# Nine late pieces of a node copy: all behind the edge layer, in runs of one row

## The diff under test

All nine late pieces (16 to 24) are issued behind the edge layer's last step, and each is split in runs of one row instead of five. The first 16 pieces stay as they are, and so does ScalarE's wait for them in step 21.

```diff
 def copy_piece(act, A, K, S, n):
-    y, x = (A[name][n * S.piece:(n + 1) * S.piece, :].rearrange("(c e j) f -> e c (j f)", e=16, j=5) for name in ("y", "x"))
+    run = 5 if n < S.first_pieces else 1
+    y, x = (A[name][n * S.piece:(n + 1) * S.piece, :].rearrange("(c e j) f -> e c (j f)", e=16, j=run) for name in ("y", "x"))
     act.dma_start(y, x).then_inc(K.copied, 16)
...
-        def later(k):
-
-            first = S.first_pieces + k - EB + 4
-            return range(first, first + 1)
...
             if k == EB - 4:
                 act.wait_ge(K.copied, 16 * S.first_pieces)
-            if EB - 4 <= k:
-                for n in later(k):
-                    copy_piece(act, A, K, S, n)
...
     def _(act):
-        for n in range(S.first_pieces + 5, S.EB):
+        for n in range(S.first_pieces, S.EB):
             copy_piece(act, A, K, S, n)
```

## The computation

```python
edge_feat = gelu((x[src] + edge_attr) @ W_pre + b_pre) * bases
aggr = segment_sum(edge_feat, dst, num_segments=N)
y = x + aggr                                   # x is copied to y, then sums are added
h = maximum(_bn(y @ W1 + b1, g1, be1), 0.0)    # layer 1
h = maximum(_bn(h @ W2 + b2, g2, be2), 0.0)    # layer 2
x = layernorm(x + y + h)
# a second graph network over relation types, with gates and an MLP, follows; then
x = layernorm(x + L1_gnn_ref(x, src, dst, edge_type_2, ...))
```

## Where the time went without the edit

| | us |
|---|---|
| median of three runs | 1966.46 |
| the three runs | 1960.60 to 1967.27 |
| the profiled execution | 1966.01 |
| its span | 1964.1 |
| TensorE busy | 1665.9 (85%) |
| VectorE busy | 1598.1 (81%) |
| ScalarE busy | 1283.5 (65%) |
| GpSimd busy | 1170.7 (60%) |

### Its profile

One profiled execution on the slowest core, in us unless ns is written; L12 is line 12 of the kernel. 1 busy time (PEld: TensorE's weight loads), 2 busy tenths in 40 slices (PEclk: granted clock), 3 DMA queues, 4 the chain that ended last, 5 costly groups with the idle time before them and its releaser, 6 DMA issues. The chain is left out here.

```text
span 1964.1 us, 25761 instructions
## 1 busy us (share of the span) xinstructions
PE 1665.9 (85%) x7871; PEld 1283.3 (65%) x7871; DVE 1598.1 (81%) x2355; ACT 1283.5 (65%) x1789; POOL 1170.7 (60%) x1274
## 2 busy tenths in 40 slices
PE   4577579999998999998666676645999999999996
PEld 3465458888887888885333333324888888888885
DVE  4668546776767988987999999994888888888886
ACT  2334336665656989896888888872666666666664
POOL 7448346676776834433555555557777577765553
PEclk9789889999999999999999999987999999999998
DMA  9999999999997999974999999964665522322111
GB/s 347 342 347 412 343 359 349 339 340 336 340 275 155 241 370 392 366 251 162 357 360 361 372 388 356 363 237 127 166 171 140 147 91 91 91 82 74 57 50 37
DMA packets 185832, 500.08 MB, mean 255 GB/s; under 512 B 26163, under 2 KB 79313, under 8 KB 185440
## 3 DMA queue, kind: packets, MB, share of 16 engines
q1 hardware_dynamic: 128160, 373.62, 52.1%
q0 software_dynamic: 47136, 73.62, 16.6%
q10 hardware_dynamic: 10400, 51.20, 6.9%
HBM read 320.80 MB, written 233.11 MB: 282 GB/s over the span
## 5 line engine op out<-in xcount | busy, mean ns | idle before, releaser
L611 POOL DMA_INDIRECT scratch_y<-sums,k_target x196 | 313.6, 1600 | 160.2 <-issue 67.3
L1090 PEld LDWEIGHTS d_pN<-k_ident,d_r 128*128 128x128 f32 x784 | 91.4, 142 | 255.1 <-ACT d_r L1110 188.4
L1121 ACT ACTIVATE d_o<-d_u,d_free 128x256 f32<-128x256 f32 x392 | 203.5, 590 | 70.9 <-POOL d_free L1158 70.8
L1090 PE MATMUL d_pN<-k_ident,d_r 128*128 128x128 f32 x784 | 121.6, 278 | 125.3 <-DVE d_u L1184 120.1
L1094 PE MATMUL d_pN<-d_y,d_free 128*128 128x512 f32 x392 | 203.2, 600 | 0.8 <-DMA d_y<-scratch_y 0.8
L931 DVE TENSOR_TENSOR d_part_l<-pT,d_part_h 128x1024 fp32r<-128x1024 f32 x98 | 119.9, 1224 | 85.5 <-ACT d_part_h L865 85.5
L865 ACT ACTIVATE d_part_h<-pT 128x1024 fp32r<-128x1024 f32 x98 | 100.4, 1026 | 135.5 <-PE pT L821 121.7
L254 POOL DMA_INDIRECT k_ring<-in_x,k_src x100 | 120.6, 1206 | 72.7 <-PE pT L282 44.2
L1155 POOL TENSOR_TENSOR d_free<-d_free,k_minus_half 128x8 f32<-128x8 f32 (+1 forms) x100 | 163.9, 1639 | 0.2
L1184 DVE SCALAR_TENSOR_TENSOR d_u<-d_pN,d_free,k_base 128x256 f32<-128x256 f32 x392 | 160.9, 472 | 0.0
L1669 ACT ACTIVATE e_gate<-pG,k_gate_b 128x512 f32<-128x512 f32 x142 | 94.4, 682 | 72.7 <-PE pG L65 72.7
(11 more groups left out here) (327 smaller groups left out, 5309.0 us busy)
## 6 DMA issues: line engine op xcount, KB each, us to landing
scratch_h<-d_h SPq DMA_DIRECT2D x153, 512.0 KB, 6.8
out<-d_o SPq DMA_DIRECT2D x97, 520.0 KB, 5.3
k_ring<-scratch_y SPq DMA_DIRECT2D x98, 512.0 KB, 8.7
d_y<-scratch_y SPq DMA_DIRECT2D x98, 512.0 KB, 7.3
scratch_y<-in_x ACTq DMA_DIRECT2D x25, 2000.0 KB, 21.6
k_ring<-scratch_h SPq DMA_DIRECT2D x78, 512.0 KB, 5.5
d_h<-scratch_h SPq DMA_DIRECT2D x75, 512.0 KB, 6.7
attr<-in_attr_t SPq DMA_DIRECT2D x25, 512.0 KB, 15.2
```

The source lines that it names most:

```text
L611: pool.indirect_dma_start(out=A["y"], out_offset=bass.IndirectOffsetOnAxis(ap=K.target[:, t:t + 1], axis=0), in_=K.sums[:, t], in_offset=N ...
L1090: pe.matmul(pN[k % 4][:, j, cc * P:(cc + 1) * P], r[:, k % 4, cc, j * P:(j + 1) * P], K.ident[:], is_transpose=True, start=j % 2 == 0 and ...
L1121: last = act.activation(o[:, k % 4, j, 0:F], u[:, k % 3, j], ACT.Identity, bias=nb[:, n, j:j + 1], scale=rs[:, n, J + j:J + j + 1])
```

## Timing with the edit

| | before | after |
|---|---|---|
| median, us (4 runs each) | 1965.19 | 2005.00 |
| lowest to highest, us | 1960.60 to 1967.27 | 1998.73 to 2007.34 |
| span of the profiled execution, us | 1964.1 | 2005.1 |

The account below looks back on a forecast made before the run. Full DMA engines bound the seam and TensorE from about 300 us, so only earlier TensorE loss, by ScalarE's hold, counts. +52 - 9 gave about +43, taken as +40: 2006 us, range 1970 to 2030.

Parts of the forecast that it names:

- Nothing later gives the time back: From about 300 us TensorE is busy 49.5 us of 50, so only TensorE time lost before then matters.
- The sum: TensorE's first product of layer 1 comes 52 us later, 9 us come back: about +43, taken as +40.
- The edge layer's gain: Edge layer's last five steps: without contention the last scan's 3.4 us wait goes; end near 229 instead of 234 us.
- The limit of the queue: Behind the edge layer: if runs count, ScalarE is held until about eight of nine pieces are copied, 293 to 317 us.
- The way to a faster kernel: At the seam: ScalarE held no longer than now, small runs let loads and stores pass, 1955 us; chance of faster 0.12.

## Review

### Why the prediction was right, and where a step missed

**The main cause.** ScalarE issues the nine late pieces ahead of its first work in layer 1, and the queue holds it there for 62.78 us; before, four issues took 14.65. Layer 1 can't start without ScalarE, so TensorE's first product came at 299.56 instead of 250.72 us, and TensorE had 0.44 us of work from 250 to 300 us instead of 40.88. A kernel with the copy as it was and only a wait added, which held ScalarE until all pieces had landed, delayed the first product by 34.84 us and took 26.6 us longer (1992.49 against 1965.88). A hold alone, with no piece moved and no run made smaller, thus costs its delay but for 8.2 us, and the changed kernel lost its delay of 48.84 but for 9.0.

**Nothing later gives the time back: right.** The prediction took TensorE as the limit from about 300 us on and counted only what it loses before. After the change it is busy 50.00 of 50 us from 300 to 350 and from 350 to 400 us, and ScalarE's first work in layer 2 came at 664.22 instead of 624.66 us, 39.56 later.

**The sum: right in size, in part by luck.** Forecast were a first product 52 us later, 9 us given back, and, with some allowance, +40 us and 2006 us. Measured were 48.84 us later, and the difference to +39.8 us leaves 9.0 given back; the time was 2005.0 us. The 9 us are those in which TensorE stood in the kernel before from 250 to 300 us, as the copy and layer 1's stores shared the DMA engines. After the change the copy was nearly done when layer 1 began. But the moment of ScalarE's release, which the sum rests on, came out by two misses that offset each other, told in the next two paragraphs: the copy began 5 us later than forecast, and one piece fewer, about 8 us, had to land.

**The edge layer's gain: wrong.** The prediction had the edge layer end near 229 instead of 234 us, because the last scan's wait of 3.42 us was put down to contention with the copy. The layer's last transposes started at 232.33 (before: 231.62), after a wait of 3.42 us once more, though no late piece was in flight: the wait is the last step's own chain of multiply and scan on VectorE, here in the kernel after.

```profile
228.56 1.22 DVE L422 TENSOR_TENSOR msg<-msg,bases 128x1024 f32<-128x1024 f32 x1 [0.79 <-ACT msg L369]
229.82 2.46 DVE L432 TENSOR_TENSOR_SCAN msg<-cont,msg 128x512 f32<-128x512 uint8 x2
```

The miss entered the sum: the late pieces began at 234.34 and not near 229.

**The limit of the queue: right in its effect, too simple in its form.** The prediction supposed that the queue counts runs, so that one piece of 2,000 one-row runs fills what five pieces of 400 runs filled, and ScalarE stays until eight of nine pieces are copied. Small runs do fill it sooner, but a stalled issue ended when the piece two ahead landed (four ahead with runs of five rows, and there the last issue went out at once with four pieces open). ScalarE was released at 297.22, within the forecast 293 to 317, as the seventh piece landed at 298.0; the eighth landed only at 305.5. Two pieces are 4,000 runs, and five of the larger kind, the most that were open, 2,000, so it is no plain count of runs. Nor is it a count of pieces: in runs of 25 rows nine issues took 6.04 us. What the queue counts stays open.

**Place and run size share the loss.** With the nine pieces moved but in runs of five rows the kernel took 1989.13 us, and with runs of one row for the nine pieces but the old places 1989.91, against 1964.91 before: +24.2 and +25.0. Together they give +39.8, less than the sum, since both lengthen one hold. The move leaves five more pieces to be issued when nothing runs beside them; the small runs let fewer be open at a time.

**The way to a faster kernel didn't open.** The forecast gave 1955 us to the case in which ScalarE is not held and small runs let loads and stores pass. With runs of 25 rows ScalarE was not held, but it took 1985.45 us, as layer 1's loads then took 32.3 us to land instead of 14.4 and its stores 40.8 instead of 18.6. With runs of one row spread over layer 1, behind every third block, single issues again held ScalarE for up to 15.25 us, and it took 1990.06. Layer 1's loads beside these small runs landed in 9.9 us (median from 234 to 300 us; 14.4 before), which fits that they pass more easily. Small runs without any hold were not reached by a run, so the 1955 us stay untested.

### What to carry to other kernels

An issue of a DMA costs its engine little only while the queue has room; look at the longest duration of the issuing line, not at its median, and at the landing of the piece that it waits for. Don't put a burst of large transfers ahead of an engine's first work of a new stage: move them to where the DMA engines have time, or to an engine that nothing waits for (no run here shows either), and cut them in as few runs as their neighbours can bear. Before a wait is put down to contention, compare it with the same step in a stretch without the transfer.

### What the runs showed of the hardware

- Issues of the same 2 MB took 557 ns with room in the queue and up to 17.16 us without (runs of five rows, all nine behind the edge layer).
- How many pieces may be open depends on the run length: behind the edge layer stalled issues ended about with the landing of the piece two ahead in runs of one row and four ahead in runs of five (with the last of the nine going out in 0.65 us all the same), while in runs of 25 rows nine went out in 6.04 us.
- The small runs were hardly a slower way to copy by themselves. Beside an idle layer 1, with GpSimd's scatters in between, pieces in runs of one row landed 7.7 to 9.0 us apart while ScalarE was held, and pieces in runs of five rows 6.8 to 8.1 us apart in the kernel with only a wait added. Beside layer 1 with all its loads and stores, though, a piece in runs of one row took up to 47.4 us to land with one behind every third block, and up to 60.2 us with one behind every fifth.
